# Folding the routing scores into the output projection and starting three experts on the first 256 tokens, in a Mamba-like layer with a mixture of experts

## The chip, the cores and the metric

One Trainium2 chip, 8 cores, one launch. Each core takes 512 of the 4 x 1024 tokens: four batch rows, each cut into a first and a second half of the sequence. The cores do not talk to each other. The metric is the device time of the slowest core in microseconds (us). Names of engines: PE is TensorE (PEld its weight loads), DVE VectorE, ACT ScalarE, POOL GpSimd, SP SyncE (it issues the DMAs).

## What is computed

The reference, cut to what matters:

```python
xz = einsum('bld,ed->ble', x, W_in); x_inner, z = split(xz, 2)     # 128 -> 2 x 192 channels
x_conv = silu(conv3(x_inner) + conv_b)
dt = softplus(einsum('blc,ec->ble', x_conv, dt_w) + dt_b)
A_exp = exp(A * dt)
y = cumsum(x_conv * dt * A_exp, axis=1) * A_exp + x_conv * Dp
x1 = layernorm(x + einsum('blc,dc->bld', y * silu(z), W_out))
scores = softmax(x1 @ gate_w.T); top_vals, top_idx = top_k(scores, 2)
for e in 8 experts:   acc += c[:, e] * ((silu(x1 @ W1 + B1) * (x1 @ W3 + B3)) @ W2 + B2)
shared:               z = silu(x1 @ sw1 + sb1) * (x1 @ sw3 + sb3) @ sw2 + sb2
out = layernorm(x1 + acc + z)
```

## The kernel before

Everything is written by hand, one instruction stream for each engine, with semaphores between them; the order of the calls at the end of each engine's block is the order of its instructions. The 192 inner channels lie in one tile of 128 (A) and one of 64 (C); of A there are a front unit (`AF`, the tokens ahead of the core's own) and an own unit (`AO`), and both halves of C share one tile. `LAST` and numbers 0 to 8 are the nine experts (8 is the shared one).

**Front part, to about 23 us.** PE projects x, ACT and DVE do the convolution, ACT `silu`, PE `dt` (`project_steps`, L263 to L280), ACT softplus and exp. DVE multiplies (`weigh_dt` L632, `weigh_decay` L638), and sums along the tokens in two halves of 256 (`cumulate` L665).

**Output projection.** `ps_out` holds x + y W_out, tokens on partitions, 128 columns for each chunk of 128 tokens, chunks 0 and 1 in bank `psA`, 2 and 3 in `psZA`. It is built in three steps: the input itself through an identity (L305), the skip term (`project_skip`, L298), and the scanned term in two halves (`project_y(0)` and `project_y(1)`, L298), each of which waits for DVE's `gate(i)` (L674). An fp32 matmul shows in the trace as two passes, so four matmuls are "x8". Between them stand `keep_warm` calls (L231): matmuls of an idle tile into a bank that nobody reads. They wait for nothing but what stands ahead of them, and PE takes them in order like all else.

**Norm and turn.** DVE `bn_stats` (L688) and `bn_aggr` (L694), ACT `Ln` and `Exp` for 1/std (L506, L508), DVE `norm_x1` (L700) into `r`, PE transposes `r` (`turn_x1`, L324), ACT copies the result as `x1h` (L498, L501: the high part, in the format of fast fp32 matmuls) and as `x1T` (L499, exact), DVE subtracts for the low part `x1l` (`low_x1`, L707). Every product of the experts is three matmuls: high by high, low weight by high, high by low (`mm3`, L224 to L226).

**Routing.** PE multiplies `x1T` with the gate weights (`score_experts`, L330, into `ps_scores`, in the bank that expert 2 uses next), DVE copies the 32 scores (L713), finds the two best of eight (`MAX8` L716 and on), ACT `exp` (L519) and a table load for `silu`, DVE the weights; PE turns them (`turn_weights`, L338), ACT copies them (`copy_weights`, L523), and PE spreads one expert's weight over all partitions (`spread_weights`, L347).

**Experts.** Layer 1 of expert 0 is done in halves of tokens (L355 to L362), the others over all 512 (`expert_1`). ACT `silu` of the gate product (`expert_silu`, L529), DVE `expert_gate` (L763), DVE `expert_weigh` (L770), ACT the high part of h (`split_h`, L536), POOL or DVE the low part, PE `expert_2`. ACT's order in this place is silu 0, 1, 2, 3, `copy_weights`, silu 4, `split_h(0)`, silu 5. DVE's is gate 0 to 4, weigh 0 and 1, gate 5. At the end the sum is turned back, normed and stored.

Of the kernel before, what the change touches and what calls it, by code (L numbers as in the profile page):

```python
# [19 lines left out]
ALU = mybir.AluOpType  # L20
ACT = mybir.ActivationFunctionType
# [20 lines left out]
def build(nc, lead_1, lead_2, w_z, w_dt, w_out_gate, w13, w2, b2, out):  # L42
# [3 lines left out]
    CR = P // 2  # L46

# [8 lines left out]
    with ExitStack() as ctx:  # L56
# [6 lines left out]
        def sem(name):  # L63
# [10 lines left out]
        wout, wgate = wout_gate[:, 0:2 * P].rearrange("p (t d) -> p t d", t=2), wout_gate[:, 2 * P:]  # L74
# [62 lines left out]
        ps_out, ps_turn = (psA[:, 0:HALF], psZA[:, 0:HALF]), (psC[:, 0:HALF], psZC[:, 0:HALF])  # L137
        ps_scores, ps_weights = psA[:, 0:NCH * NE], psDF
        ps_sum, ps_fin = (psDC[:, 0:HALF], psC[:, 0:HALF]), (psDF[:, 0:HALF], psDO[:, 0:HALF])
        ps_c = (psZA[:], psA[:, 0:T])  # L140

        bank_of = [0, 1, 2, 3] + [1 - k % 2 for k in range(4, NX)]
        g_banks, u_banks = (psDF, psDO, psDC, psZA[:]), (psA[:, T:2 * T], psZC[:], psA[:, 0:T], psC[:])
# [8 lines left out]
        cleared, constants_built, ident_built = sem("cleared"), sem("constants_built"), sem("ident_built")  # L152
        idle_cleared, gaps_cleared, pick_built = sem("idle_cleared"), sem("gaps_cleared"), sem("pick_built")
# [20 lines left out]
        scores_ready, scores_copied, shifted_ready, exps_ready, routing_steps = (sem(n) for n in (  # L174
            "scores_ready", "scores_copied", "shifted_ready", "exps_ready", "routing_steps"))
# [45 lines left out]
        def _(pe):  # L221
# [73 lines left out]

            def project_out_part(t, src, c, start, stop):
                at = slice(c * P, (c + 1) * P)
                return pe.matmul(ps_out[c // 2][:, c % 2 * P:(c % 2 + 1) * P], src[:, t, at], wout[:, t, :],  # L298
                                 start=start, stop=stop)

            def project_skip():

                pe.wait_ge(ident_built, 1)
                for c in range(NCH):
                    pe.matmul(ps_out[c // 2][:, c % 2 * P:(c % 2 + 1) * P], x_own[:, c * P:(c + 1) * P],  # L305
                              ident[:], start=(c % 2 == 0), stop=False)
                pe.wait_ge(wout_loaded, 16)
# [13 lines left out]
            def turn_x1(i):  # L321
                for c in (2 * i, 2 * i + 1):
# [4 lines left out]
            def score_experts(i):  # L327
                pe.wait_ge(x1_copied, i + 1)
                for c in (2 * i, 2 * i + 1):
                    last = pe.matmul(ps_scores[:, c * NE:(c + 1) * NE], x1T[:, c * P:(c + 1) * P], wgate,  # L330
                                     start=True, stop=True)
                last.then_inc(scores_ready, 1)

            def turn_weights():
                pe.wait_ge(weights_ready, 1)
                pe.wait_ge(g_silu_done, 1)
                for c in range(NCH):
                    last = pe.transpose(ps_weights[:, c * P:(c + 1) * P], comb[:, c, :], ident[:])  # L338
                last.then_inc(weights_turned, 1)

            def spread_weights(e):

                if e < 2:
                    pe.wait_ge(gated, 4 - e)
# [5 lines left out]
            def first_expert_high(i):  # L350
# [3 lines left out]
                for a, dst in enumerate((ps_g[0], ps_u[0])):  # L354
                    pe.matmul(dst[:, at], w13_h[:, 0, a], x1h[:, at], start=True, stop=False)  # L355
                    pe.matmul(dst[:, at], w13_l[:, 0, a], x1h[:, at], start=False, stop=False)

            def first_expert_low(i):
                at = slice(i * HALF, (i + 1) * HALF)
                pe.wait_ge(x1_low, i + 1)  # L360
                pe.matmul(ps_g[0][:, at], w13_h[:, 0, 0], x1l[:, at], start=False, stop=True).then_inc(g_ready, 1)
                pe.matmul(ps_u[0][:, at], w13_h[:, 0, 1], x1l[:, at], start=False, stop=True).then_inc(u_ready, 1)  # L362

            def expert_1(k):

                pe.wait_ge(w13_low, k // GROUP + 1)
                if k == 2:
                    pe.wait_ge(scores_copied, 1)
                if k == 3:
                    pe.wait_ge(x1_high, 2)  # L370
# [36 lines left out]
            project_steps()  # L407
            project_skip()
            keep_warm(psC, 6)
# [17 lines left out]
            expert_1(2)  # L427
# [27 lines left out]
        def _(act):  # L455
# [38 lines left out]
            def copy_x1(i):  # L494
                at = slice(i * HALF, (i + 1) * HALF)
                act.wait_ge(x1_turned, i + 1)
                if i == 0:
                    act.activation(x1h[:, at], ps_turn[i], ACT.Copy).then_inc(x1_high, 1)  # L498
                act.activation(x1T[:, at], ps_turn[i], ACT.Copy).then_inc(x1_copied, 1)  # L499
                if i == 1:  # L500
                    act.activation(x1h[:, at], ps_turn[i], ACT.Copy).then_inc(x1_high, 1)  # L501
# [23 lines left out]
            def expert_silu(k):  # L525
                act.wait_ge(g_ready, k + 2)
# [33 lines left out]
            x1_inv_std(0)  # L560
            x1_inv_std(1)
            copy_x1(0)
            copy_x1(1)
# [26 lines left out]
        def _(dve):  # L590
# [94 lines left out]
            def x1_stats(i):  # L685
                dve.wait_ge(out_projected, i + 1)
                for c in (2 * i, 2 * i + 1):
                    last = dve.bn_stats(stats[:, c], ps_out[i][:, c % 2 * P:(c % 2 + 1) * P])  # L688
                last.then_inc(x1_sums_done, 1)
# [7 lines left out]
            def norm_x1(i):  # L697
                dve.wait_ge(x1_rstd_ready, i + 1)
                for c in (2 * i, 2 * i + 1):
                    dve.tensor_scalar(r[:, c], ps_out[i][:, c % 2 * P:(c % 2 + 1) * P], mv[:, c, 0:1], rstd[:, c:c + 1],  # L700
                                      ALU.subtract, ALU.mult).then_inc(x1_ready, 1)

            def low_x1(i):
                at = slice(i * HALF, (i + 1) * HALF)
                dve.wait_ge(x1_high, i + 1)
                dve.wait_ge(x1_copied, i + 1)
# [3 lines left out]

            def compare_scores():
                dve.wait_ge(scores_ready, 2)
                dve.tensor_copy(flat(lg), ps_scores).then_inc(scores_copied, 1)  # L713
                dve.wait_ge(scores_copied, 1)
# [45 lines left out]
            def expert_gate(k):  # L760
                dve.wait_ge(g_silu_done, k + 1)
                dve.wait_ge(u_ready, k + 2)
# [46 lines left out]
            weigh_dt(AF)  # L809
            weigh_dt(C)  # L810
            weigh_dt(AO)
            weigh_decay(C)
# [9 lines left out]
            gate(1)  # L822
            x1_stats(0)
            x1_mean_var(0)
            x1_stats(1)
            x1_mean_var(1)
            norm_x1(0)
            norm_x1(1)
            low_x1(0)
# [36 lines left out]
        def _(pool):  # L866
            def build_constants():
                pool.memset(ident[:], 0.0)
# [7 lines left out]
                                   pattern=[[-1, P]], channel_multiplier=1).then_inc(ident_built, 1)  # L876
                pool.memset(group_keep[:, 0:NCH * NE:NE], 0.0)
# [123 lines left out]
```

## Time and profile before

| what | us |
|---|---|
| median of 3 runs | 60.04 (59.88 to 65.1) |
| the profiled execution, slowest core | 59.84 |
| its span (core 5, first to last instruction) | 58.1 |
| outside the span | 1.74 |
| spans of the 8 cores | 57.0 to 58.1 |
| PE busy, PEld busy | 51.8 (89%), 41.3 (71%) |
| DVE, ACT, POOL busy | 40.0 (69%), 33.2 (57%), 23.3 (40%) |

PE's busy time contains the `keep_warm` matmuls, so it is no measure of useful work. The profile has a chain of waits (what ended last, followed back), a timeline of each engine with the idle time ahead of an instruction and what released it, and the granted clock of PE in 40 slices.

### The profile page before, as it was taken

What the parts mean: (1) busy time and instruction counts of PE and PEld (TensorE: products, weight loads), DVE (VectorE), ACT (ScalarE), POOL (GpSimd) and SP (SyncE); (2) the same over time, 40 slices, a digit from 0 to 9 for tenths busy, and PEclk for the clock granted to TensorE, in tenths of its full rate; (3) what the DMA queues carried; (4) which work ended last, traced back from release to release, by engine and by line L of the source; (5) the groups of instructions that cost most, each with busy time, mean ns of one, the idle gap of its engine ahead of it and who ended that gap; (6) DMA issues with size and microseconds to landing.
All of it is one profiled execution on the core that took longest, in us unless ns stands there. A gap on an engine that the chain in (4) does not pass through costs nothing.

```text
span 58.1 us, 920 instructions; the slowest of 8 cores (57.0 to 58.1 us)
## 1 busy us (share of the span) xinstructions
PE 51.8 (89%) x312; PEld 41.3 (71%) x312; DVE 40.0 (69%) x100; ACT 33.2 (57%) x56; POOL 23.3 (40%) x32
## 2 busy tenths in 40 slices
PE   2999999999999999989999999999999999996000
PEld 2994364263499999879979887887879989992000
DVE  3002179996453699995955888958799789928940
ACT  4300466979999992003380697845994667930600
POOL 6896000980000699999910000000964575300000
PEclk9999999999999999999999999999999999999955
DMA  0699989970000000000000000000000000000033
GB/s 0 165 313 196 231 279 300 278 270 26 0 0 11 0 0 0 0 6 0 0 0 0 0 0 0 0 0 0 11 0 0 0 6 0 0 0 0 0 88 92
DMA packets 1988, 3.30 MB, mean 57 GB/s; under 512 B 192, under 2 KB 1216, under 8 KB 1984
## 3 DMA queue, kind: packets, MB, share of 16 engines
q1 hardware_dynamic: 1984, 3.25, 20.0%
q8 instruction: 2, 0.03, 0.2%
q14 instruction: 2, 0.02, 0.1%
HBM read 2.99 MB, written 0.26 MB: 56 GB/s over the span
## 4 chain that ended last, share of the span: by engine, by line
PE 46%; DVE 7%; DVEq 1%; issue 0%
PE psD L226 5%; PE psD L225 5%; PE psD L224 5%; PE psD L231 3%; PE psC L226 2%; PE psC L224 2%; PE psC L225 2%; PE psZA L298 2%; DVE o_tm L796 2%; PE psA L347 2%; PE psZC L226 2%; PE psZC L225 2%; PE psZC L224 2%; PE psZA L347 2%; DVE stats L785 2%; DVE y L674 1%
## 5 line engine op out<-in xcount | busy, mean ns | idle before, releaser
L926 POOL TENSOR_TENSOR h_l<-conv,h_h 128x512 fp32r<-128x512 f32 x2 | 2.5, 1290 | 11.3 <-ACT h_h L536 11.3
L231 PE MATMUL psD<-idle 128*128 128x128 f32 x32 | 5.7, 353 | 1.1 <-DVE idle L594 1.1
L231 PE MATMUL psC<-idle 128*128 128x128 f32 x52 | 6.1, 275 | 0.0
L231 PEld LDWEIGHTS psD<-idle 128*128 128x128 f32 x32 | 5.4, 261 | 1.1 <-DVE idle L594 1.1
L529 ACT ACTIVATE s_act<-psD,lead 128x512 f32<-128x512 f32 x8 | 5.4, 687 | 1.1 <-PE psD L226 0.5
L231 PEld LDWEIGHTS psC<-idle 128*128 128x128 f32 x52 | 6.0, 192 | 0.0
L892 POOL TENSOR_TENSOR decayed_z<-ae,sz 128x512 f32<-128x512 f32 x2 | 2.5, 1279 | 6.5 <-ACT ae L480 6.5
L461 ACT ACTIVATE conv<-psA,lead 128x512 f32<-128x512 f32 x2 | 1.5, 772 | 4.6 <-PE psA L234 4.6
L601 DVE SCALAR_TENSOR_TENSOR conv<-psA,lead,conv 128x511 f32<-128x511 f32 (+1 forms) x4 | 3.0, 748 | 1.5 <-ACT conv L461 1.5
L910 POOL TENSOR_TENSOR w_l<-w_raw,w_h 128x768 fp32r<-128x768 f32 x2 | 3.6, 1810 | 0.0
L506 ACT ACTIVATE log_var<-mv,eps 128x2 f32<-128x2 f32 x2 | 0.6, 298 | 5.3 <-DVE mv L694 5.3
L926 POOL TENSOR_TENSOR h_l<-term,h_h 128x512 fp32r<-128x512 f32 x2 | 2.6, 1292 | 1.9 <-ACT h_h L536 1.9
L801 DVE CAST pick_r<-pick 128x1024 fp32r<-128x1024 f32 x1 | 0.7, 694 | 3.8 <-POOL pick L884 3.8
L632 DVE TENSOR_TENSOR psD<-dt,xconv 128x512 f32<-128x512 f32 x3 | 2.0, 699 | 1.9 <-ACT dt L476 1.9
L263 PE MATMUL psD<-xconv,wdt_sb 128*128 128x512 f32 x6 | 3.3, 627 | 0.0
L234 PE MATMUL psA<-lead 128*128 128x512 f32 x4 | 3.0, 848 | 0.0
L224 PE MATMUL psD<-x1h,w_h 128*128 128x512 f32 x7 | 2.8, 406 | 0.0
L225 PE MATMUL psD<-x1h,w_l 128*128 128x512 f32 x7 | 2.8, 397 | 0.0
L226 PE MATMUL psD<-x1l,w_h 128*128 128x512 f32 x7 | 2.8, 395 | 0.0
L536 ACT ACTIVATE h_h<-conv 128x512 fp32r<-128x512 f32 x3 | 1.9, 630 | 1.5 <-DVE conv L770 1.5
L896 POOL CAST w_h<-w_raw 128x768 fp32r<-128x768 f32 x1 | 0.8, 822 | 4.7 <-DMA w_raw<-w_dram 4.7
L536 ACT ACTIVATE h_h<-term 128x512 fp32r<-128x512 f32 x3 | 1.9, 630 | 1.3 <-DVE term L770 1.3
(203 smaller groups left out, 157.7 us busy)
## 6 DMA issues: line engine op xcount, KB each, us to landing
w_raw<-w_dram SPq DMA_DIRECT2D x3, 384.0 KB, 9.4
w_raw<-w_dram SPq DMA_DIRECT2D x1, 576.0 KB, 8.9
lead<-lead_dram SPq DMA_DIRECT2D x1, 352.0 KB, 3.3
lead<-lead_dram SPq DMA_DIRECT2D x1, 288.5 KB, 3.8
out_dram<-o_tm SPq DMA_DIRECT2D x2, 128.0 KB, 1.9
wdt_sb<-w_dt_dram SPq DMA_DIRECT2D x1, 224.0 KB, 4.9
wout_gate<-w_out_gate_dram SPq DMA_DIRECT2D x1, 132.0 KB, 5.7
wz_sb<-w_z_dram SPq DMA_DIRECT2D x1, 128.0 KB, 4.0
```

What stands on the lines that cost most here:

```text
L224: pe.matmul(dst, wh, mh, start=start, stop=False)
L225: pe.matmul(dst, wl, mh, start=False, stop=False)
L226: return pe.matmul(dst, wh, ml, start=False, stop=stop)
L231: pe.matmul(dst[:, 0:P], idle[:], idle[:], start=True, stop=True)
L234: return pe.matmul(dst, weights, x, start=True, stop=True)
L263: return pe.matmul(dst, wdt_sb[:, cols], xconv[:, u], start=start, stop=stop)
L529: act.activation(s_act[:, k % 2], ps_g[k], ACT.Silu, bias=b13[:, 0, k:k + 1]).then_inc(g_silu_done, 1)
L536: act.activation(h_h[:, k], h[k], ACT.Copy).then_inc(hidden_high[k], 1)
L601: dve.scalar_tensor_tensor(out=conv[:, u, at], in0=src, scalar=const(u, w), in1=conv[:, u, at], op0=ALU.mult, op1=ALU.add).then_inc(convol ...
L892: pool.tensor_tensor(decayed_z[:, t], ae[:, u], sz[:, t], ALU.mult).then_inc(decayed_z_ready, 1)
L910: pool.tensor_tensor(group(w13_l, g), group(w13_raw, g), group(w13_h, g).bitcast(F32), ALU.subtract).then_inc(w13_low, 1)
L926: pool.tensor_tensor(h_l[:, k], h[k], h_h[:, k].bitcast(F32), ALU.subtract).then_inc(hidden_low[k], 1)
```

## The change

**Scores by the output projection.** The output weights get 8 more columns. `center` is a 128 x 136 matrix: I - 1/128 and beside it (I - 1/128) times the gate weights. A projection by it gives the centred x and, in columns 128 to 135, the scores up to 1/std. PE builds both in the kernel: `fold_gate` (one matmul of 8 columns), a DVE copy (`copy_fold_gate`), `fold_out` (two matmuls of 136 columns), a DVE copy of 128x272 (`copy_fold`). All matmuls into `ps_out` have 136 columns. `score_experts` and the copy of the scores go; DVE multiplies the 8 columns by 1/std (`scale_scores`).

**First half ahead.** DVE does the statistics of half 0 ahead of `gate(1)`, and ACT's high part of half 0 comes ahead of the second 1/std. `x1T` is copied behind `low_x1`, which doesn't wait for it any more.

**Three experts in halves.** Layer 1 of experts 0, 1 and 2 is computed for tokens 0 to 255 (0 and 1 ahead of `turn_x1(1)`, 2 behind it), and then for tokens 256 to 511. Some PSUM banks change their use for this.

**Fillers.** `keep_warm` stood 6 + 7 + 10 times between `project_skip` and `project_y(0)`, 3 times ahead of `project_y(1)`, and 8 times behind it. Now it is 2 + 2 in the folding, 1 + 7 + 10 ahead of `project_y(0)`, 7 ahead of `project_y(1)` and none behind it.

POOL gets one memset and one `affine_select` of 128x128 for `center`, ahead of the constants that DVE casts at 5.4 us.

PE, from the last `dt` matmul to the second half of the projection (`wout_gate` and `wout` are the output weights, `center` the new matrix). Before:

```order
L263 MATMUL psD<-xconv,wdt_sb 128x512
L305 MATMUL psA<-ident,lead 128x128 [waits ident_built]
L298 MATMUL psA<-wout_gate,skip 128x128 [waits skip_ready,wout_loaded]
L231 MATMUL psC<-idle 128x128 x6
L231 MATMUL psC<-idle 128x128 [waits dt_done]
L231 MATMUL psC<-idle 128x128 [waits term_ready0]
L231 MATMUL psC<-idle 128x128 x9
L298 MATMUL psA<-wout_gate,y 128x128 [waits y_ready]
```

Now:

```order
L268 MATMUL psD<-xconv,wdt_sb 128x512
L306 MATMUL psZC<-wout_gate,center 128x8 [waits z_silu_done,wout_loaded,center_built]
L236 MATMUL psC<-idle 128x128 x2
L311 MATMUL psZC<-center,wout_gate 128x136 [waits fold_copied]
L322 MATMUL psA<-center,lead 128x136 x2
L316 MATMUL psA<-wout,skip 128x136 [waits skip_ready,fold_copied]
L236 MATMUL psC<-idle 128x128 [waits dt_done]
L236 MATMUL psC<-idle 128x128 x6
L236 MATMUL psC<-idle 128x128 [waits term_ready0]
L236 MATMUL psC<-idle 128x128 x9
L316 MATMUL psA<-wout,y 128x136 [waits y_ready]
```

The folding with its two waits on DVE stands ahead of the input and skip terms; 22 fillers stand ahead of `project_y(0)` in place of 23.

DVE, from the last sum along the tokens to the search for the two best experts (`stats` are the statistics, `r` the normed tokens, `lg` the scores). Before:

```order
L674 TENSOR_TENSOR y<-psD,decayed_z 128x2x256 [waits decayed_z_ready,summed_c,summed_a]
L688 BN_STATS stats<-psA 128x6 [waits out_projected]
L688 BN_STATS stats<-psZA 128x6 [waits out_projected]
L700 TENSOR_SCALAR r<-psA,mv,rstd 128x128 [waits x1_rstd_ready]
L700 TENSOR_SCALAR r<-psZA,mv,rstd 128x128 [waits x1_rstd_ready]
L707 TENSOR_TENSOR x1l<-psC,x1h 128x256 [waits x1_copied,x1_high]
L707 TENSOR_TENSOR x1l<-psZC,x1h 128x256 [waits x1_copied,x1_high]
L713 COPY lg<-psA 128x32 [waits scores_ready]
L716 MAX top<-lg 128x8 [waits scores_copied]
```

Now:

```order
L711 BN_STATS stats<-psA 128x6 [waits out_projected]
L697 TENSOR_TENSOR y<-psD,decayed_z 128x2x256 [waits decayed_z_ready,summed_c,summed_a]
L723 TENSOR_SCALAR r<-psA,mv,rstd 128x128 [waits x1_rstd_ready]
L745 TENSOR_TENSOR lg<-psA,rstd 128x16 [waits x1_rstd_ready]
L711 BN_STATS stats<-psZA 128x6 [waits out_projected]
L729 TENSOR_TENSOR x1l<-psC,x1h 128x256 [waits x1_high]
L723 TENSOR_SCALAR r<-psZA,mv,rstd 128x128 [waits x1_rstd_ready]
L745 TENSOR_TENSOR lg<-psZA,rstd 128x16 [waits x1_rstd_ready]
L729 TENSOR_TENSOR x1l<-psZC,x1h 128x256 [waits x1_high]
L751 MAX top<-lg 128x8 [waits scores_scaled]
```

The second `gate` (L674, now L697) stands behind the statistics of half 0, and the search no longer stands behind a matmul and a copy of the scores.

The diff, cut to its core:

```diff
-        ps_out, ps_turn = (psA[:, 0:HALF], psZA[:, 0:HALF]), (psC[:, 0:HALF], psZC[:, 0:HALF])
-        ps_scores, ps_weights = psA[:, 0:NCH * NE], psDF
+        ps_out = tuple(bank[:, 0:2 * DS].rearrange("p (c n) -> p c n", c=2) for bank in (psA, psZA))
+        ps_turn = psC[:, 0:HALF], psZC[:, 0:HALF]
+        ps_fold_gate, ps_fold = psZC[:, 0:NE], psZC[:, NE:NE + 2 * DS].rearrange("p (t n) -> p t n", t=2)
...
+            def fold_gate():
+                pe.wait_ge(center_built, 1)
+                pe.wait_ge(wout_loaded, 16)
+                pe.wait_ge(z_silu_done, 2)
+                pe.matmul(ps_fold_gate, center[:, 0:P], wgate, start=True, stop=True).then_inc(folded, 1)
+            def fold_out():
+                pe.wait_ge(fold_copied, 1)
+                for t in range(2):
+                    last = pe.matmul(ps_fold[:, t], wout_rows[:, t * P:(t + 1) * P], center[:],
+                                     start=(t == 0), stop=(t == 1))
+                last.then_inc(folded, 1)
...
-            keep_warm(psC, 6)
+            fold_gate()
+            keep_warm(psC, 2)
+            fold_out()
+            project_input()
+            keep_warm(psC, 2)
+            project_skip()
+            keep_warm(psC, 1)
...
-            keep_warm(psC, 3)
+            keep_warm(psC, 7)
             project_y(1)
-            keep_warm(psDF, 8)
             turn_x1(0)
+            expert_half_high(0, 0)
+            expert_half_low(0, 0)
+            expert_half_high(1, 0)
+            expert_half_low(1, 0)
             turn_x1(1)
-            first_expert_high(0)
-            score_experts(0)
-            first_expert_low(0)
-            score_experts(1)
-            first_expert_high(1)
-            first_expert_low(1)
-            expert_1(1)
-            expert_1(2)
+            pe.wait_ge(scores_scaled, 1)
+            pe.wait_ge(x1_copied, 1)
+            expert_half_high(2, 0)
+            expert_half_low(2, 0)
+            for k in range(3):
+                expert_half_high(k, 1)
+                expert_half_low(k, 1)
             expert_1(3)
...
             x1_inv_std(0)
+            high_x1(0)
             x1_inv_std(1)
             copy_x1(0)
+            high_x1(1)
             copy_x1(1)
...
+            def scale_scores(i):
+                dve.wait_ge(x1_rstd_ready, i + 1)
+                at = slice(2 * i, 2 * i + 2)
+                dve.tensor_tensor(lg[:, at], ps_out[i][:, :, P:DS], rstd[:, at].unsqueeze(2).broadcast_to([P, 2, NE]),
+                                  ALU.mult).then_inc(scores_scaled, 1)
...
             weigh_dt(AF)
+            copy_fold_gate()
             weigh_dt(C)
             weigh_dt(AO)
+            copy_fold()
```

## Rows read from the trace of the kernel before

**Rows 1.** Chain of waits, in order of time: start us, us, what

```profile
25.23 0.70 DVE y L674
...
25.98 1.16 PE psZA L298 x8
...
29.71 0.36 PE psD L355
...
52.08 0.43 DVE fin L780
```

**Rows 2.** Timeline of PE and PEld: start, us, what, idle before and releaser

```profile
15.87 0.61 PE L305 MATMUL psA<-ident,lead 128*128 128x128 f32 x4
...
18.54 5.30 PE L231 MATMUL psC<-idle 128*128 128x128 f32 x46
...
23.94 0.97 PEld L298 LDWEIGHTS psA<-wout_gate,y 128*128 128x128 f32 x8 [0.29 <-DVE y L674]
23.94 1.16 PE L298 MATMUL psA<-wout_gate,y 128*128 128x128 f32 x8
24.93 0.83 PE L231 MATMUL psC<-idle 128*128 128x128 f32 x6
...
30.14 0.54 PEld L330 LDWEIGHTS psA<-wout_gate,x1T 128*128 128x128 f32 x4
...
30.60 0.19 PEld L361 LDWEIGHTS psD<-x1l,w_h 128*128 128x128 f32 x1
```

**Rows 3.** Timeline of DVE, three places where it waits in the front part

```profile
7.53 1.54 DVE L601 SCALAR_TENSOR_TENSOR conv<-psA,lead,conv 128x511 f32<-128x511 f32 x2 [1.47 <-ACT conv L461]
...
16.60 1.30 DVE L632 TENSOR_TENSOR psD<-dt,xconv 128x512 f32<-128x512 f32 x2 [0.61 <-ACT dt L476]
...
19.29 0.70 DVE L638 SCALAR_TENSOR_TENSOR psD<-psD,ae 128x512 f32<-128x512 f32 x1 [1.39 <-ACT ae L480]
```

**Rows 4.** Timeline of DVE, PE and ACT from the statistics to the routing

```profile
27.18 0.50 DVE L688 BATCH_NORM_STATS2 stats<-psZA 128x6 f32<-128x128 f32 x2 [0.56 <-PE psZA L298]
...
27.87 0.70 DVE L700 TENSOR_SCALAR r<-psA,mv,rstd 128x128 f32<-128x128 f32 x2
...
28.56 0.73 DVE L700 TENSOR_SCALAR r<-psZA,mv,rstd 128x128 f32<-128x128 f32 x2
...
28.76 0.38 PE L324 MATMUL psC<-ident,r 128*128 128x128 f32 x2
...
29.18 0.39 ACT L498 ACTIVATE x1h<-psC 128x256 fp32r<-128x256 f32 x1 [0.66 <-PE psC L324]
...
30.43 0.42 DVE L707 TENSOR_TENSOR x1l<-psZC,x1h 128x256 fp32r<-128x256 f32 x1
...
31.50 0.19 DVE L713 COPY lg<-psA 128x32 f32<-128x32 f32 x1 [0.65 <-PE psA L330]
...
31.72 0.37 DVE L716 MAX8 top<-lg 128x8 f32<-128x8 f32 x4
```

**Rows 5.** Timeline of PE, ACT and DVE in the expert stage

```profile
34.90 0.40 PE L224 MATMUL psZA<-x1h,w_h 128*128 128x512 f32 x1
...
35.48 0.69 ACT L529 ACTIVATE s_act<-psD,lead 128x512 f32<-128x512 f32 x1 [0.31 <-DVE conv L763]
...
36.14 0.69 ACT L529 ACTIVATE s_act<-psZA,lead 128x512 f32<-128x512 f32 x1
...
36.95 0.60 ACT L523 ACTIVATE cT<-psD 128x512 fp32r<-128x512 f32 x1
...
37.66 0.69 ACT L529 ACTIVATE s_act<-psD,lead 128x512 f32<-128x512 f32 x1
...
38.42 0.75 DVE L763 SCALAR_TENSOR_TENSOR term<-psZC,lead,s_act 128x512 f32<-128x512 f32 x1 [0.81 <-ACT s_act L529]
...
40.42 0.19 PEld L347 LDWEIGHTS psA<-cT,pick_r 128*128 128x128 f32 x1 [0.21 <-DVE conv L770]
```

**Rows 6.** The page's PE clock in 40 slices of the span, tenths of full speed

```profile
PEclk9999999999999999999999999999999999999955
```

More of the change, by code:

```diff
@@ L46, in build @@
     CR = P // 2
+    DS = P + NE
     LEAD_1, NSMALL = lead_1.shape[1], 2 * 7 + 2 * NX + 1
@@ L173, in build @@
             "x1_ready", "x1_turned", "x1_high", "x1_copied", "x1_low"))
-        scores_ready, scores_copied, shifted_ready, exps_ready, routing_steps = (sem(n) for n in (
-            "scores_ready", "scores_copied", "shifted_ready", "exps_ready", "routing_steps"))
+        scores_scaled, shifted_ready, exps_ready, routing_steps = (sem(n) for n in (
+            "scores_scaled", "shifted_ready", "exps_ready", "routing_steps"))
         weights_split, weights_ready, weights_turned, weights_copied, weights_spread = (sem(n) for n in (
@@ L294, in project_steps, with project_input @@
                 step_from(psDO, DT_AA, AO, stop=True).then_inc(dt_multiplied, 1)
+            def fold_gate():
[9 more added lines that the diff above has]
+                last.then_inc(folded, 1)
             def project_out_part(t, src, c, start, stop):
-                at = slice(c * P, (c + 1) * P)
-                return pe.matmul(ps_out[c // 2][:, c % 2 * P:(c % 2 + 1) * P], src[:, t, at], wout[:, t, :],
+                return pe.matmul(ps_out[c // 2][:, c % 2], src[:, t, c * P:(c + 1) * P], wout[:, t],
                                  start=start, stop=stop)
+            def project_input():
+                for c in range(NCH):
+                    pe.matmul(ps_out[c // 2][:, c % 2], x_own[:, c * P:(c + 1) * P], center[:],
+                              start=(c % 2 == 0), stop=False)
             def project_skip():
[L303 to L307, printed above, removed]
+                pe.wait_ge(fold_copied, 2)
                 pe.wait_ge(skip_ready, 2)
@@ L325, in turn_x1 @@
                 last.then_inc(x1_turned, 1)
[L327 to L332, printed above, removed]
             def turn_weights():
+                pe.wait_ge(ident_built, 1)
                 pe.wait_ge(weights_ready, 1)
@@ L353, in first_expert_high, with expert_half_low @@
                 pe.wait_ge(x1_high, i + 1)
[L354 to L358, printed above, removed]
+                for a, dst in enumerate((ps_g[k], ps_u[k])):
+                    pe.matmul(dst[:, at], w13_h[:, k, a], x1h[:, at], start=True, stop=False)
+                    pe.matmul(dst[:, at], w13_l[:, k, a], x1h[:, at], start=False, stop=False)
+            def expert_half_low(k, i):
                 at = slice(i * HALF, (i + 1) * HALF)
                 pe.wait_ge(x1_low, i + 1)
-                pe.matmul(ps_g[0][:, at], w13_h[:, 0, 0], x1l[:, at], start=False, stop=True).then_inc(g_ready, 1)
-                pe.matmul(ps_u[0][:, at], w13_h[:, 0, 1], x1l[:, at], start=False, stop=True).then_inc(u_ready, 1)
+                pe.matmul(ps_g[k][:, at], w13_h[:, k, 0], x1l[:, at], start=False, stop=True).then_inc(g_ready, 1)
+                pe.matmul(ps_u[k][:, at], w13_h[:, k, 1], x1l[:, at], start=False, stop=True).then_inc(u_ready, 1)
             def expert_1(k):
                 pe.wait_ge(w13_low, k // GROUP + 1)
-                if k == 2:
-                    pe.wait_ge(scores_copied, 1)
                 if k == 3:
-                    pe.wait_ge(x1_high, 2)
+                    pe.wait_ge(scores_scaled, 2)
                     pe.wait_ge(x1_copied, 2)
@@ L492, in split_b2, with high_x1 @@
                 act.activation(b2_hl[:], b2_raw[:], ACT.Copy).then_inc(b2_high, 1)
+            def high_x1(i):
+                at = slice(i * HALF, (i + 1) * HALF)
+                act.wait_ge(x1_turned, i + 1)
+                act.activation(x1h[:, at], ps_turn[i], ACT.Copy).then_inc(x1_high, 1)
             def copy_x1(i):
                 at = slice(i * HALF, (i + 1) * HALF)
-                act.wait_ge(x1_turned, i + 1)
-                if i == 0:
-                    act.activation(x1h[:, at], ps_turn[i], ACT.Copy).then_inc(x1_high, 1)
+                act.wait_ge(x1_low, i + 1)
                 act.activation(x1T[:, at], ps_turn[i], ACT.Copy).then_inc(x1_copied, 1)
-                if i == 1:
-                    act.activation(x1h[:, at], ps_turn[i], ACT.Copy).then_inc(x1_high, 1)
             def x1_inv_std(i):
@@ L687, in x1_stats @@
                 for c in (2 * i, 2 * i + 1):
-                    last = dve.bn_stats(stats[:, c], ps_out[i][:, c % 2 * P:(c % 2 + 1) * P])
+                    last = dve.bn_stats(stats[:, c], ps_out[i][:, c % 2, 0:P])
                 last.then_inc(x1_sums_done, 1)
@@ L705, in low_x1, with copy_fold_gate, copy_fold @@
                 dve.wait_ge(x1_high, i + 1)
[L706 removed]
                 dve.tensor_tensor(x1l[:, at], ps_turn[i], x1h[:, at].bitcast(F32), ALU.subtract).then_inc(x1_low, 1)
             flat = lambda t: t[:].rearrange("p c e -> p (c e)")
+            def copy_fold_gate():
+                dve.wait_ge(folded, 1)
+                dve.tensor_copy(center[:, P:DS], ps_fold_gate).then_inc(fold_copied, 1)
+            def copy_fold():
+                dve.wait_ge(folded, 2)
+                dve.tensor_copy(wout[:], ps_fold).then_inc(fold_copied, 1)
+            def scale_scores(i):
[3 more added lines that the diff above has]
+                                  ALU.mult).then_inc(scores_scaled, 1)
             def compare_scores():
[L712 to L714 removed]
+                dve.wait_ge(scores_scaled, 2)
                 for c in range(NCH):
@@ L821, in _ @@
             cumulate(0, 1)
-            gate(1)
             x1_stats(0)
             x1_mean_var(0)
+            gate(1)
+            norm_x1(0)
+            scale_scores(0)
             x1_stats(1)
             x1_mean_var(1)
-            norm_x1(0)
+            low_x1(0)
             norm_x1(1)
-            low_x1(0)
+            scale_scores(1)
             low_x1(1)
@@ L876, in build_constants @@
                                    pattern=[[-1, P]], channel_multiplier=1).then_inc(ident_built, 1)
+                pool.affine_select(out=center[:, 0:P], in_=center[:, 0:P], compare_op=ALU.not_equal, fill=1.0 - 1.0 / P,
+                                   base=0, pattern=[[-1, P]], channel_multiplier=1).then_inc(center_built, 1)
                 pool.memset(group_keep[:, 0:NCH * NE:NE], 0.0)
```

27 lines of the change are left out of this document (16 added, 11 removed).

## The prediction

> **What bounds the kernel now.** I read the chain of waits first. Up to 29.7 us it runs through DVE and PE in turn: the last `gate` on DVE at 25.23, the second half of the projection on PE at 25.98, then norm and turn, until PE starts expert 0 at 29.71; from there it is PE alone, without a gap, to 52.08, where DVE adds x1 [rows 1]. So two stretches matter: DVE, ACT and PE in turn from 23 to 32 us, and PE's block of experts. I then read the timelines for how much slack the others have in these two stretches. PE reaches `project_y(0)` early: its loads stand still for 0.29 us, released by DVE's y at 23.94 [rows 2]. In the expert stage the slack of ACT and DVE is small: ACT's fifth `silu` starts at 37.66, 0.11 us after the copy of the weights has ended (36.95 + 0.60), and PE waits 0.21 us for DVE ahead of the fourth spread of weights at 40.42 [rows 5]. Whatever lets PE arrive earlier there meets these two.
>
> **Front part.** POOL's two new instructions of 128x128 come ahead of a cast that has 1.47 us to spare before DVE's first tap [rows 3]. I cost them at nothing. The copy of 8 columns stands ahead of `weigh_dt(C)`, for which DVE waits 0.61 us until 16.60 [rows 3]. The first fold starts where the input term did, 15.87; two passes, and the 0.17 us by which a group's end lies behind its last pass (23.94 + 1.16 against 24.93) [rows 2], give 16.3; a copy of 32 columns took 0.19 [rows 4], so 16.5: inside the wait. The copy of 272 columns costs between 0.19 and the 0.65 of one 128x512 product (1.30 for two) [rows 3]; I take 0.45, as `low_x1` over 256 columns took 0.42 [rows 4]. It runs from 17.90 to 18.35, inside the 1.39 us that DVE waits until 19.29 [rows 3]. On DVE the folding is free.
>
> **On PE it is not.** PE has no gap between 15.87 and 23.65. The input and skip terms are 24 passes in 2.67 us, the 23 fillers 46 passes in 5.11 (18.54 to 23.94 less 0.29): 0.111 each [rows 2]. Now there are:
> - the first fold, two passes of a full weight load: four such loads with 8 columns took from 30.14 to 30.60, 0.115 each [rows 2]: 0.23
> - 22 fillers, 44 passes by 0.111: 4.88
> - 28 passes of 136 columns (fold 4, input 8, skip 16), between 0.111 (the load hides them) and 0.118 (in proportion); I take 0.116: 3.25
>
> That is 8.36 us, so `project_y(0)` starts at 24.23, not 23.94: 0.29 late. The second fold copy comes at 18.35, about when PE asks for it (15.87 + 0.23 + 0.44 + 0.46 + 0.93 + 0.44 = 18.37). The bounds: 24.04 if the wide passes cost nothing and a fold pass is as cheap as a filler's, and 24.8 if each of the two round trips through DVE costs 0.3 us more.
>
> The load of a 128-wide tile showed 0.115 us a pass whether or not the columns were few [rows 2]. The Trainium skill, "TensorE: Matmul & The Clock Gate", section "LDWEIGHTS (loading the stationary operand)", says a load's time goes by the columns of the stationary tile alone, and gives 107 ns for 128. By that rule the 8 columns would cost nothing and the forecast would be 0.1 us lower.
>
> **The two halves.** From `project_y(i)` to its statistics it takes 1.20 us (25.98 to 27.18) [rows 1, 4], so half 0 is at 25.45. DVE is free at 25.23; it loses 0.2 us there. From statistics to the next large operation it takes 0.69 (27.18 to 27.87) [rows 4]: `gate(1)` at 26.14, 0.91 later than before. `project_y(1)` follows 0.75 after it (25.23 to 25.98) [rows 1]: 26.89. The seven fillers end at 24.23 + 0.93 + 1.55 = 26.71 and don't hold it up. Statistics of half 1 at 28.12, norm 1.38 later (27.18 to 28.56) at 29.50, done at 30.23 [rows 4].
> Half 0 meanwhile: PE is free at 27.91, x1h starts 0.42 after a turn (28.76 to 29.18) and takes 0.39 [rows 4], and PE follows 0.14 later (29.71 less 29.57): expert 0 at 28.86, 0.85 earlier. Between 29.71 and 34.90 PE does 12 passes of 256, 12 of 512 and 8 passes of scores [rows 1, 5]; with 0.115 for the latter a pass of 256 is 0.119. The 12 passes of experts 0 and 1 end at 30.28, just as the normed half 1 is there. Turn, copy, low part: x1h(1) 30.70 to 31.09, `low_x1(1)` 31.13, and the search for the best experts at about 31.55. It was at 31.72 behind the scores and their copy [rows 4]. **The routing gains only 0.17 us**: what goes away (0.65 us of waiting for the scores at 31.50 and the copy [rows 4]) is mostly given back by the 0.91 us of `gate(1)`.
> PE itself gains more: turn to 30.53, expert 2's half to 31.25, 18 passes to 33.4. Expert 3 starts 1.5 us earlier than 34.90 [rows 5].
>
> **What is left of that.** Behind the routing ACT's and DVE's work is the same, and starts 0.17 earlier. ACT's third and fourth `silu` are paced by DVE (0.31 us of waiting at 35.48) and shift by 0.17; the fourth starts at 35.97, ends its slot 0.66 later [rows 5], and the copy of the weights starts at 36.63, no longer waiting for PE's turn of them: 0.32 earlier than 36.95. The fifth `silu` follows at 37.26 instead of 37.66 [rows 5]; PE has its g long before (33.4 + 1.43 + 0.45 + 0.71 = 36.0). So 0.40 us, and gate 4 (38.42), weigh 0 and 1 and the spread at 40.42 [rows 5] come 0.40 earlier. PE stands idle for some 0.5 us waiting for the copied weights at 36.7, and again for DVE ahead of 40.02. From there its block is the same and full: the add at 51.68, the time 59.84 - 0.40 = 59.44. The median of the runs is 60.04, 0.2 above the profiled execution; I put the forecast between the two scales, at 59.5.
>
> **Rivals.**
> 1. *The folding makes the kernel slower.* Same chain, other size: PE stands still twice for DVE's copies, because two fillers (0.44 us) are too few. A delay of `project_y(0)` is paid in full through statistics, `gate(1)` and routing. At 24.8 and with 0.1 for the wide passes of the second half the time is 59.44 + 0.57 + 0.1 = 60.1; it decides from a start at 24.63. For it: PE has no gap to take it up, and the second copy is wanted at the moment it ends. Against: DVE's waits cover both copies [rows 3].
> 2. *PE's gain comes through whole.* 59.84 - 1.45 = 58.4. For it: the chain is PE alone from 29.71 [rows 1]. Against: the 0.21 us of waiting at 40.42 and the 0.11 at 37.66 [rows 5]. It needs ACT and DVE a full microsecond earlier, and I find 0.17. The Trainium skill, "Perfetto Trace Analysis", section "Identifying the Most-Contended Engine", would have one work on the engine with the highest occupancy first; here that is PE, and read as a forecast it says this rival.
> 3. *The clock falls in PE's new waits.* The page shows PE's clock full in every slice but the last two, behind PE's last work [rows 6], and full through gaps of 0.29 us [rows 2]. If the new gaps (0.5 us at 28.3, 0.5 at 36.7, 0.3 at 39.7) brought 1.2 us of the following work to 1.2 GHz, that work would take twice as long: 59.44 + 1.2 = 60.7; slower than before from 0.4 us of such work.
>
> **How the numbers follow.** The forecast's own case, 0.66: `project_y(0)` between 23.94 and 24.5 gives 59.15 to 59.75 by the same chain, and some 0.1 for the other scale. Rival 1, 0.17 (60.1, up to 60.3). Rival 2, 0.11 (58.4). Rival 3, 0.06 (60.7 and up). Time 59.5; the range 58.7 to 60.3 leaves out most of rivals 2 and 3. A change under 2%, 1.2 us, is about what a measurement of this kernel can't tell from none: faster needs under 58.84, rival 2 and a rest of the first case, 0.12; slower needs over 61.24, the far end of rival 3, 0.03; the same 0.85.
>
> **What would show it.** Right: in the trace of the changed kernel `project_y(0)` starts at 24.1 to 24.4 with no idle time released by DVE's y; statistics of half 0 at 25.4 behind a short wait for PE; both fold copies inside DVE's waits; expert 0 near 28.9, expert 3 near 33.4; the fifth `silu` near 37.3, and PE waiting some 0.5 us for ACT's copy of the weights and again for DVE ahead of the fourth spread. Wrong: PE without gaps from 29 us on (rival 2), `project_y(0)` at 24.6 or later (rival 1), a granted clock under full between 28 and 52 us (rival 3), or a search for the best experts that is later than 31.72.

## The result and the profile after

| | before | after |
|---|---|---|
| median of the runs, us | 60.04 | 59.09 (59.05 to 59.62, 5 runs) |
| ratio of the runs, 95% interval | | 0.9867 (0.9843 to 0.9891) |
| spans of the 8 cores | 57.0 to 58.1 | 56.4 to 57.8 |
| PE, PEld, DVE, ACT, POOL busy, us | 51.8, 41.3, 40.0, 33.2, 23.3 | 50.8, 40.6, 40.4, 33.1, 23.7 |

The kernel is 1.3% faster: inside the range, and within 2%, but by 0.8 us (the ratio) to 0.95 us (the medians) where 0.54 had been forecast from the median. A few executions (65.1 us in the kernel before) run in a slower state, with a lower granted clock on some cores; they count in the medians of this document, but not in its ratios. The two profiled executions are only 0.22 us apart (59.84 and 59.62). The span alone says little of the change, since it holds the wait for the first inputs: DVE's first `weigh_dt` lies between 14.2 and 15.6 us, differently in each core and run. What follows it lies within 0.03 us of the median in all cores of the kernel before and of the changed one. So all times that are compared below are counted **from DVE's first `weigh_dt`** (15.29 us in the core shown of before, 15.61 in that of after; where that instruction itself came late in a core, from the first scan less 6.47 us, its usual distance). By this count the first add of x1 comes at 36.76 us before and at 36.02 after, medians of the eight cores: the change is worth 0.74 us there. From that add to the end of DVE's last instruction it is 3.72 us in both.

The timeline of PE after the change, the places of [rows 2]:

```profile
16.16 0.28 PE L306 MATMUL psZC<-wout_gate,center 128*128 128x8 f32 x2
...
18.66 1.15 PE L316 MATMUL psA<-wout,skip 128*128 128x136 f32 x8
19.65 1.09 PE L316 MATMUL psZA<-wout,skip 128*128 128x136 f32 x8
...
20.57 4.18 PE L236 MATMUL psC<-idle 128*128 128x128 f32 x36
...
24.48 1.00 PEld L316 LDWEIGHTS psA<-wout,y 128*128 128x128 f32 x8
24.59 1.09 PE L316 MATMUL psA<-wout,y 128*128 128x136 f32 x8
```

The 0.29 us of idle time ahead of `project_y(0)` are gone: the group starts 0.33 us later than before by the common count (8.98 against 8.65) and y lies ready. The eight passes of 136 columns from 19.65 to 20.57 took 0.115 us each, the eight ahead of them 0.124.

DVE, the places of [rows 3]: both copies of the fold lie inside waits for ACT, which are shorter by about what the copies took (0.27 + 0.17 + 0.17 for 0.61, and 1.04 for 1.39, where the copy took 0.43).

```profile
16.48 0.17 DVE L735 COPY center<-psZC 128x8 f32<-128x8 f32 x1 [0.17 <-PE psZC L306]
...
16.91 1.30 DVE L655 TENSOR_TENSOR psD<-dt,xconv 128x512 f32<-128x512 f32 x2 [0.27 <-ACT dt L495]
...
18.13 0.43 DVE L739 COPY wout<-psZC 128x272 f32<-128x272 f32 x1
...
19.60 0.70 DVE L661 SCALAR_TENSOR_TENSOR psD<-psD,ae 128x512 f32<-128x512 f32 x1 [1.04 <-ACT ae L499]
```

From the statistics to the routing, the places of [rows 4]:

```profile
25.72 0.50 DVE L711 BATCH_NORM_STATS2 stats<-psA 128x6 f32<-128x128 f32 x2 [0.21 <-PE psA L316]
...
26.42 0.66 DVE L697 TENSOR_TENSOR y<-psD,decayed_z 128x512 f32<-128x512 f32 x1
...
29.11 0.36 PE L369 MATMUL psD<-x1h,w_h 128*128 128x256 f32 x1 [0.56 <-ACT x1h L516]
...
29.74 0.73 DVE L723 TENSOR_SCALAR r<-psZA,mv,rstd 128x128 f32<-128x128 f32 x2 [0.29 <-ACT rstd L529]
...
31.45 0.42 DVE L729 TENSOR_TENSOR x1l<-psZC,x1h 128x256 fp32r<-128x256 f32 x1 [0.89 <-ACT x1h L516]
...
31.79 0.36 DVE L751 MAX8 top<-lg 128x8 f32<-128x8 f32 x4
```

DVE waits 0.21 us for the late `project_y(0)`. Expert 0 starts 0.92 us earlier than before by the common count (13.50 against 14.42), the search for the best experts only 0.23 (16.18 against 16.41).

The expert stage, the places of [rows 5]:

```profile
33.77 0.40 PE L229 MATMUL psZA<-x1h,w_h 128*128 128x512 f32 x1
...
36.19 0.69 ACT L550 ACTIVATE s_act<-psZA,lead 128x512 f32<-128x512 f32 x1
...
36.78 0.59 ACT L544 ACTIVATE cT<-psD 128x512 fp32r<-128x512 f32 x1
...
37.25 0.69 ACT L550 ACTIVATE s_act<-psD,lead 128x512 f32<-128x512 f32 x1
...
37.41 0.19 PEld L361 LDWEIGHTS psA<-cT,pick_r 128*128 128x128 f32 x1 [0.68 <-ACT cT L544]
...
39.97 0.19 PEld L361 LDWEIGHTS psZA<-cT,pick_r 128*128 128x128 f32 x1 [0.33 <-DVE conv L805]
```

PE starts expert 3 1.45 us earlier (18.16 against 19.61), but the copy of the weights starts only 0.49 earlier and the fifth `silu` 0.73. PE's loads now stand still for 0.68 us for ACT's copy, and for 0.33 us for DVE ahead of the fourth spread. The chain of waits says the same: before, it was PE alone from 29.71 on [rows 1]; now it leaves PE at 31.01 and runs through ACT and DVE, the table load and the `silu` calls, until PE has the copied weights at 37.41.

```profile
31.03 0.39 ACT x1h L516
...
31.45 0.42 DVE x1l L729
31.87 0.29 DVE top L751 x4
...
32.66 1.28 ACT L588
...
33.95 0.70 ACT s_act L550
...
36.19 0.69 ACT s_act L550
36.88 0.49 ACT cT L544
...
37.41 0.50 PE psA L361
```

The granted clock is full until PE's last work, as in [rows 6]:

```profile
PEclk9999999999999999999999999999999999999955
```

### The profile page after: what moved, and what is told of

Same layout as the page of the kernel before. It is cut to its first block, busy times and chain, and to the rows that moved or that the text cites. A ratio compares the mean times of both kernels' runs of the same rounds, so it can differ in the third digit from the quotient of the medians.

```text
span 57.8 us, 931 instructions; the slowest of 8 cores (56.4 to 57.8 us)
## 1 busy us (share of the span) xinstructions
PE 50.8 (88%) x312; PEld 40.6 (70%) x312; DVE 40.4 (70%) x103; ACT 33.1 (57%) x56; POOL 23.7 (41%) x34
## 4 chain that ended last, share of the span: by engine, by line
PE 67%; DVE 13%; ACT 11%; issue 3%; DVEq 1%; ACTq 0%
PE psC L236 11%; PE psD L236 7%; DVE conv L624 5%; PE psD L268 4%; PE psA L239 4%; PE psZA L316 3%; ACT s_act L550 3%; PE psA L316 3%; PE psD L231 2%; PE psD L230 2%; PE psD L229 2%; ACT L588 2%; PE psA L361 2%; PE psZA L361 2%; PE psD L275 2%
## 5 line engine op out<-in xcount | busy, mean ns | idle before, releaser
L236 PE MATMUL psC<-idle 128*128 128x128 f32 x58 | 7.2, 276 | 0.0
L236 PEld LDWEIGHTS psC<-idle 128*128 128x128 f32 x58 | 6.8, 192 | 0.0
L550 ACT ACTIVATE s_act<-psD,lead 128x512 f32<-128x512 f32 x7 | 4.7, 685 | 0.6 <-PE psD L231 0.5
L236 PE MATMUL psD<-idle 128*128 128x128 f32 x16 | 3.8, 431 | 1.1 <-DVE idle L617 1.1
L236 PEld LDWEIGHTS psD<-idle 128*128 128x128 f32 x16 | 3.5, 330 | 1.1 <-DVE idle L617 1.1
```

The lines of the kernel that those rows point to most:

```text
L236: pe.matmul(dst[:, 0:P], idle[:], idle[:], start=True, stop=True)
```

## The experiments

The times of the table are medians over the eight cores of one profiled execution, worked out from their timelines, counted as said above. For the two runs with doubled searches the search is the second set. Each ratio is to runs of the kernel before made beside that experiment, whose medians were 59.93 to 59.96 us. The first two experiments tell which engine is the limit, the next ones what each part of the change is worth.

| kernel | search for the best | add of x1 | median us | ratio to before (95%) |
|---|---|---|---|---|
| before | 16.41 | 36.76 | 60.04 | 1 |
| the change | 16.18 | 36.02 | 59.09 | 0.9867 (0.9843 to 0.9891) |
| p1_after_pe | 16.17 | 36.02 | 59.12 | 0.9878 (0.9841 to 0.9915) |
| p2_before_pe | 16.42 | 37.23 | 60.29 | 1.0066 (1.0044 to 1.0088) |
| d1_after_dve | 16.44 | 36.18 | 59.41 | 0.9914 (0.9884 to 0.9945) |
| d2_before_dve | 16.70 | 36.64 | 59.74 | 0.998 (0.9961 to 1.0) |
| f1_fewer | 15.93 | 35.77 | 58.94 | 0.9835 (0.9794 to 0.9877) |
| c1_whole | 16.04 | 36.55 | 59.70 | 0.9957 (0.9927 to 0.9986) |
| e1_fold | 15.20 | 35.91 | 59.12 | 0.9821 (0.9769 to 0.9873) |
| a1_pad | 16.17 | 35.91 | 59.11 | 0.9853 (0.9817 to 0.989) |
| g1_fold_7 | 15.20 | 35.72 | 58.91 | 0.9817 (0.9787 to 0.9846) |
| g2_fold_7_pad | 15.20 | 35.59 | 59.00 | 0.9831 (0.9803 to 0.986) |
| h1_gate_first | 16.26 | 36.11 | 59.30 | 0.99 (0.9875 to 0.9926) |
| b1_pad | 16.42 | 36.65 | 59.81 | 0.9989 (0.997 to 1.0008) |

Most intervals of the ratios overlap. The stretch to the add tells apart what the whole time can't; it leaves out what differs ahead of `weigh_dt` and behind the add. In five kernels one or two cores lie 0.1 to 0.3 us behind the others from `project_y(0)` on; the medians don't follow them.

**A delay of PE, in the changed kernel and in the one before.**

```diff
 # expert_1(3), ahead of its first matmul
+                    keep_warm(psZA, 2)
```

> The changed kernel with 2 more fillers (4 passes, 0.45 us of PE) right ahead of expert 3, and nothing else. Measured by the stretch from DVE's first weigh_dt to the first add of x1 (36.78 us before, 36.01 after the change) and by the time. Theory: in the changed kernel the stretch behind the routing is set by DVE and ACT, PE waits for the copied weights and again ahead of the fourth spread, so the 0.45 us vanish: 0 to +0.1 us. Rival (PE's block sets the time, as the chain of waits says for before): +0.45 us.

> The kernel before with the same 2 fillers ahead of expert 3. Both theories: there PE is full from 29.7 us, so +0.40 to +0.45 us; if it is less, PE had slack before too and my reading of the chain of waits was wrong.

Measured: the changed kernel doesn't move (36.02), the one before pays 0.47 us. In p1_after_pe PE then waits a shorter time for ACT's copy of the weights, 0.26 us where it was 0.68:

```profile
37.10 0.19 PEld L361 LDWEIGHTS psA<-cT,pick_r 128*128 128x128 f32 x1 [0.26 <-ACT cT L545]
```

**A delay of DVE in the routing, in both.**

```diff
 # compare_scores(), with top_more a new tile behind top
                 for c in range(NCH):
+                    dve.max(top_more[:, c], lg[:, c])
+                for c in range(NCH):
                     last = dve.max(top[:, c], lg[:, c])
```

> The changed kernel with the four searches for the best experts done twice on DVE (the second set goes to a tile that nobody reads), some 0.37 us in the routing. Theory: all of it is paid, +0.35 to +0.4 us. Rival (PE's block sets the time): 0.

> The kernel before with the same four further searches. Theory: the fifth silu waits for PE at 37.66 and the copy of the weights for PE's turn at 36.95, so DVE's delay is taken up: 0 to +0.1 us. If it is +0.35, DVE and ACT were already the limit before the change.

Measured: four more searches cost 0.26 to 0.29 us of DVE, not 0.37; four in a row overlap. In the changed kernel the fifth `silu` moved by those 0.27 us (21.91 against 21.64), but the add only by 0.16. In the kernel before the fifth `silu` stood still, and the add came 0.12 us *earlier*. So the two engines' roles are as the theory says, each in its kernel, but both runs won some 0.1 us behind the fourth spread that neither theory has. In both the matmuls of the experts' second layer followed each other faster. The new tile had moved all tiles behind it; a1_pad asks whether that is it.

**Fewer fillers ahead of `project_y(0)`.**

```diff
-            keep_warm(psC, 10)
+            keep_warm(psC, 8)
             project_y(0)
```

> The changed kernel with 8 fillers instead of 10 in the last group ahead of project_y(0) (0.45 us of PE less). All times here count from DVE's first weigh_dt. Theory: the late project_y(0) (8.98, y would allow 8.65) is paid in full through the statistics of half 0 (10.11, DVE is free at 9.94): statistics 9.94, search for the best experts 16.01, fifth silu 21.47, first add of x1 35.85 instead of 36.02, so -0.17 us. Rival (the lateness is hidden, PE's block decides): 36.02. Other rival (with fewer fillers the clock falls): the granted clock shows it and the add comes later.

Measured: 35.77, 0.25 us earlier, the search at 15.93. `project_y(0)` starts at 8.64, 0.34 us earlier, and the statistics of half 0 at 9.88, 0.24 earlier. There DVE is the limit: it takes them right behind its scan, without waiting. I had put that limit at 9.94.

```profile
23.85 1.40 DVE L688 TENSOR_TENSOR_SCAN psD<-psD,zeros 128x256 f32<-128x256 f32 x2
25.22 0.50 DVE L711 BATCH_NORM_STATS2 stats<-psA 128x6 f32<-128x128 f32 x2
```

So of the lateness of `project_y(0)`, 0.34 us, DVE's scan hides 0.1, and the rest is paid to the end. The clock stayed full. Without two of the fillers PE makes up for the folding.

**Experts 1 and 2 over all tokens again.**

```diff
             expert_half_low(0, 0)
-            expert_half_high(1, 0)
-            expert_half_low(1, 0)
             turn_x1(1)
+            expert_half_high(0, 1)
+            expert_half_low(0, 1)
+            expert_1(1)
             pe.wait_ge(scores_scaled, 1)
             pe.wait_ge(x1_copied, 1)
-            expert_half_high(2, 0)
-            expert_half_low(2, 0)
-            for k in range(3):
-                expert_half_high(k, 1)
-                expert_half_low(k, 1)
+            expert_1(2)
```

> The changed kernel with experts 1 and 2 over all 512 tokens again, expert 0 in halves as before; DVE's and ACT's order stay. This gives the worth of the halves. Theory: PE starts expert 3 at 19.3 instead of 18.16 after the first weigh_dt, too late for the turn of the weights; fifth silu 22.05 instead of 21.64, the add at 36.4 instead of 36.02: the halves are worth 0.4 us. Rival (PE's gain is not used at all): 36.0.

Measured: 36.55, so the halves are worth 0.53 us (0.4 expected). PE now waits for the normed second half and then again for its copy (second line), starts expert 3 at 19.39 instead of 18.16, and ACT waits for PE's turn of the weights:

```profile
30.20 0.56 PE L344 MATMUL psZC<-ident,r 128*128 128x128 f32 x2 [0.25 <-DVE r L720]
31.32 0.36 PE L369 MATMUL psD<-x1h,w_h 128*128 128x256 f32 x1 [0.56 <-ACT x1h L513]
...
36.94 0.60 ACT L541 ACTIVATE cT<-psD 128x512 fp32r<-128x512 f32 x1 [0.30 <-PE psD L352]
```

**The folding alone.** c1_whole with, besides, DVE's order and the fillers as before the change:

```diff
-            x1_stats(0)
-            x1_mean_var(0)
             gate(1)
-            norm_x1(0)
-            scale_scores(0)
+            x1_stats(0)
+            x1_mean_var(0)
             x1_stats(1)
             x1_mean_var(1)
-            low_x1(0)
+            norm_x1(0)
             norm_x1(1)
+            scale_scores(0)
             scale_scores(1)
+            low_x1(0)
             low_x1(1)
...
-            keep_warm(psC, 7)
+            keep_warm(psC, 3)
             project_y(1)
+            keep_warm(psDF, 8)
             turn_x1(0)
+            turn_x1(1)
```

ACT's order changes too: both 1/std come first, then both high parts, then the two `x1T`. That is not the order of the kernel before, where both `x1T` stood ahead of the second high part; what this is worth alone was not measured.

> The folding alone: scores by the output projection, but DVE's order (gate(1) ahead of the statistics of half 0, both statistics ahead of the norms), the fillers behind project_y(0) and the whole experts 1 and 2 as before the change; ACT copies x1h of both halves first. Theory: gate(1) isn't delayed, so the search for the best experts comes at 15.25 after the first weigh_dt (16.42 before, 16.18 in the changed kernel), and PE is the limit again, full from 14.4: expert 3 at 18.6, fifth silu 21.3, the add at 35.7. The folding alone would then be 1.1 us faster than before and 0.3 faster than the whole change. Rival (the first half ahead is where the gain comes from): the add at 36.4 or later.

Measured: the search at 15.20 and the add at 35.91. That is 0.85 us earlier than before and 0.11 earlier than the whole change; 1.1 and 0.3 had been expected, and the miss is there by the fifth `silu` (21.48 instead of 21.3). The time can't tell the two apart (0.9821, 0.9769 to 0.9873, against 0.9867); the stretch can. PE is the limit again: it starts expert 0 at 14.44, as in the kernel before (14.42), and expert 3 0.86 us earlier. That is about the eight passes of the scores, 0.115 us each, which are gone from its block. ACT waits for PE with the copy, and with the fifth `silu`, which lets DVE wait 1.08 us.

```profile
30.48 0.36 DVE L749 MAX8 top<-lg 128x8 f32<-128x8 f32 x4
...
36.06 0.60 ACT L542 ACTIVATE cT<-psD 128x512 fp32r<-128x512 f32 x1 [0.45 <-PE psD L352]
...
37.53 0.75 DVE L796 SCALAR_TENSOR_TENSOR term<-psD,lead,s_act 128x512 f32<-128x512 f32 x1 [1.08 <-ACT s_act L548]
```

With this the change falls into three steps at the add: folding -0.85, the first half ahead with its fillers and ACT's order (c1_whole against e1_fold) +0.64, the halves of experts 1 and 2 -0.53; together -0.74. The +0.64 can be followed in the timelines: from e1_fold to c1_whole `gate(1)` goes from 9.94 to 10.81, the search from 15.20 to 16.04, expert 3 from 18.74 to 19.39.

**One filler less behind `project_y(1)`, on top of the folding alone.** `keep_warm(psDF, 8)` becomes 7.

> The folding alone (e1_fold) with 7 instead of 8 fillers between project_y(1) and the turn of half 0. Theory: there PE is the limit from expert 0 on (14.44 after the first weigh_dt), and the eighth filler holds up the turn (r is there at 13.28, PE is free at 13.5). Expert 0 at 14.25, the add at 35.7 instead of 35.90. Rival (DVE and ACT are the limit there as in the changed kernel): 35.9.

Measured: expert 0 at 14.26, the add at 35.72, as expected. It has the lowest median of all, 58.91 us, 0.9817 (0.9787 to 0.9846); f1_fewer at 58.94 is not to be told from it by the time, and 0.05 us behind it by the stretch.

**`gate(1)` first, with the halves kept.**

```diff
-            x1_stats(0)
-            x1_mean_var(0)
             gate(1)
+            x1_stats(0)
+            x1_mean_var(0)
             norm_x1(0)
-            scale_scores(0)
             x1_stats(1)
             x1_mean_var(1)
             low_x1(0)
+            scale_scores(0)
             norm_x1(1)
...
-            keep_warm(psC, 7)
+            keep_warm(psC, 3)
             project_y(1)
+            keep_warm(psDC, 4)
             turn_x1(0)
```

> The changed kernel with gate(1) ahead of the statistics of half 0 again, and the norm of half 0 ahead of the statistics of half 1; three fillers ahead of project_y(1), four behind it; the halves of three experts stay. Theory: gate(1) behind the statistics cost the routing; with it first project_y(1) starts at 10.69, the search for the best experts at 15.95 instead of 16.18, expert 0 at 13.6, DVE and ACT stay the limit, and the add comes at 35.8. Rival (the order of gate(1) is worth nothing to the time): 36.0.

Measured: 36.11, 0.09 *later* than the change, the search at 16.26. My expectation missed by 0.3 us. `gate(1)` and `project_y(1)` come as early as in the folding alone (9.93 and 10.68), but the statistics of half 1 start at 12.56, not at 11.91, since DVE first waits 0.60 us for the first 1/std and norms half 0. So the normed half 1 is there only 0.2 us earlier than in the change, and PE takes it late: it has the first halves of experts 0 and 1 ahead of the turn in its order.

```profile
29.17 0.73 DVE L724 TENSOR_SCALAR r<-psZA,mv,rstd 128x128 f32<-128x128 f32 x2
...
30.33 0.38 PE L344 MATMUL psZC<-ident,r 128*128 128x128 f32 x2
```

r is complete at 29.90, the turn starts at 30.33. In the changed kernel the norm ends at 30.47 and the turn starts at 30.62. So the halves ahead of `turn_x1(1)` hold back the routing, here by 0.4 us, as soon as the norm is faster. Whether `gate(1)` first pays with the turn moved ahead of expert 1's half was not tried.

**An unused tile.**

```diff
         top = sb("top", [P, NCH, 8])
+        sb("pad", [P, 32])
```

> The changed kernel with a tile of 128x32 fp32 that nobody uses, allocated behind top: all later tiles lie 128 bytes a partition further on. In the two runs with doubled searches, which had such a tile, the passes of the second layer with the low weights took 0.112 to 0.114 us instead of 0.118 to 0.119, and the stretch behind the fourth spread was 0.1 us shorter. If the place of the tiles does that: the add at 35.92 instead of 36.02. If it was something else: 36.02.

> The kernel before with the unused tile of 128 bytes a partition behind top and nothing else. From the run with doubled searches I expect the add at 36.65 instead of 36.77, all of it behind the fourth spread. If 36.77, the place of the tiles does nothing here and the doubled searches did it in another way.

> g1_fold_7 with the unused tile of 128 bytes a partition behind top. If the place of the tiles works here as in the changed kernel (0.12 us), the add comes 0.12 earlier than in g1_fold_7, at 35.6; this would be the fastest version, 1.2 us under before.

Measured: 0.11 us at the add in all three kernels or a little more (35.91 for 36.02, 36.65 for 36.76, 35.59 for 35.72), all of it behind the fourth spread. The added bytes are all that differs, so the place of the tiles does it. It accounts for the 0.11 us that d1_after_dve and d2_before_dve had left open. The last 24 matmuls of the second layer, first and last, in the changed kernel:

```profile
48.95 0.28 PE L229 MATMUL psC<-h_h,w_h 128*128 128x256 f32 x1
...
51.66 0.28 PE L231 MATMUL psZC<-h_l,w_h 128*128 128x256 f32 x1
```

and in a1_pad:

```profile
48.41 0.28 PE L230 MATMUL psC<-h_h,w_h 128*128 128x256 f32 x1
...
51.04 0.28 PE L232 MATMUL psZC<-h_l,w_h 128*128 128x256 f32 x1
```

23 starts in 2.71 us, 0.118 each, against 2.63, 0.114 each. Over the eight cores the medians are 0.118 and 0.115; the granted clock is full in both kernels. In the whole time it is not to be seen (59.11 against 59.09; 0.9989 with an interval that holds 1).

## Why the prediction was right where it was, and where it wasn't

- **The folding on PE.** Forecast: `project_y(0)` at 24.23, which is 8.94 from the first `weigh_dt`; measured 8.98. From the first fold to `project_y(0)` it took 8.43 us (16.16 to 24.59), where 8.36 had been added up. The 28 passes of 136 columns took 3.30 us of it, 0.118 each on average: at the upper of the two bounds, though most groups took 0.115 or 0.116. The eight that took 0.124 are the first of the skip term, which PE takes right behind the second fold copy (18.13 + 0.43; PE at 18.66). (The lower bound of the start, 24.04, is summed wrongly: its own terms give 24.08.) The Trainium skill, "TensorE: Matmul & The Clock Gate", section "LDWEIGHTS (loading the stationary operand)", lets the load depend on the stationary columns alone. If the load alone had set the pace here, the wider passes would have stayed at 0.111; they took 0.115, so it did not. The forecast had 0.2 of the 0.29 us lost, and f1_fewer shows 0.24 of 0.34; in full, as rival 1 has it, the delay is not paid.
- **The copies on DVE at nothing.** Right: the waits behind them shrank by about as much. POOL's two instructions cost nothing either: DVE's first tap still waits 1.40 us for ACT (1.47 before).
- **The two halves.** Statistics 10.11 (forecast 10.16), `gate(1)` 10.81 (10.85), `project_y(1)` 11.52 (11.60), expert 0 13.50 (13.57), search 16.18 (16.26). Each step was 0.04 to 0.08 us early, and the gain of the routing 0.23 instead of 0.17. That the later `gate(1)` eats the gain of the routing is shown by e1_fold against c1_whole: 0.87 us between the `gate(1)`, 0.84 between the searches.
- **PE's own gain**, 1.5 us to expert 3: 1.45. That it doesn't come through is shown by p1_after_pe: 0.45 us more of PE work cost nothing.
- **What is left of it.** This is the term that was mis-sized: 0.40 us forecast, 0.74 measured at the add. The mechanism, ACT and DVE as the limit behind the routing, was right (p1 and d1 against p2 and d2). The sum put 0.66 from the fourth `silu` to the copy, which is the distance from the third `silu` to the fourth, paced by DVE, and 0.63 from the copy to the fifth `silu`, about the copy's whole duration. In the changed kernel, where ACT waits for nothing in between, the distances from start to start were 0.59 (36.19 to 36.78) and 0.47 (36.78 to 37.25): 0.23 us less together, and all later work moved with them. The rest is the early search (0.06 us) and small waits. PE's loads stood still for 0.68 us ahead of the copied weights and 0.33 ahead of the fourth spread, where 0.5 and 0.3 had been forecast.
- **The rivals.** The slower one needed `project_y(0)` at 24.63, that is 9.34; it came at 8.98. PE's gain coming through whole, to which "Identifying the Most-Contended Engine" of the Trainium skill's "Perfetto Trace Analysis" would lead, fell: PE stayed the busiest engine (88%; its weight loads 70%, as much as DVE), and yet was not the limit between 31.0 and 37.4 us. The granted clock stayed full through PE's wait of 0.56 us ahead of expert 0 and the 0.68 us in which its loads stood still.
- **The total.** 0.74 us of the stretch explain the 0.8 us of the ratio within its interval; the 0.95 between the medians holds some of the scatter of the front part.
- **What I hadn't asked:** whether the parts of the change help each other. The folding alone gives more at the add than the whole change; the first half ahead costs 0.64, because `gate(1)` and with it the whole second half comes later. Putting `gate(1)` first in the changed kernel doesn't give that back (h1_gate_first), as DVE's and PE's orders hold the second half up in other places. The halves of experts 1 and 2 win 0.53 of that back by filling PE's hole.

## What to carry to other kernels

When a change lets the full engine start earlier, look for the next instruction that needs something of another engine, and add up that engine's chain from start to start, taken from pairs of the same two instructions with no wait between them; whole durations are too long. Fillers that keep an engine busy stand in its order like real work: count them again when something is put ahead of them. A reordering that brings the first half ahead can delay the second by as much (here expert 0 came 0.92 us earlier and `gate(1)` 0.87 later), and if the second half sets the end (here the routing), the gain belongs to the other part of the change: build each part alone.

## What the hardware showed that I had not expected

- The place of a tile in SBUF changed the pace of PE: with all tiles from a certain one on moved by 128 bytes a partition, matmuls of the second layer (256 columns, fast fp32) followed each other after 0.114 or 0.115 us instead of 0.118, at the same full clock. It was seen in five kernels with the added bytes. Which of the tiles matters was not tried.
- Back-to-back instructions of ACT start before the one ahead has ended: a copy of 128x512 lasts 0.59 us, and the next `silu` started 0.47 us after it.
- Four searches of 128x8 in a row on DVE cost 0.26 to 0.29 us, where one group of four shows 0.36 to 0.37 from first start to last end.
